# Last low-rank step moved into the first batch's projections, second y_hi ahead of V's copy, and the last two output projections ahead of the tail's feed-forwards

**Profiler page.** The page is one execution under the profiler, slowest core; times in us unless marked ns, Lnnn a source line. Parts: engine busy times, 40 slices in busy tenths (PEclk is TensorE's granted clock), DMA queues, the critical chain, the costliest instruction groups (busy, mean ns, idle before and its releaser), DMA issues.

```text
span 383.8 us, 8643 instructions
## 1 busy us (share of the span) xinstructions
PE 375.2 (98%) x3311; PEld 343.4 (89%) x3311; DVE 286.2 (75%) x579; ACT 194.4 (51%) x376; POOL 83.9 (22%) x134
## 2 busy tenths in 40 slices
PE   8999999999999999999999999999999999999996
PEld 5687888999989999899999999899998999899995
DVE  5878856899558974789558995589747896488674
ACT  4568466636436455445456364365555464563210
POOL 5601220003600063002800036000630014001223
PEclk9999999999999999999999999999999999999999
DMA  6700020000110021000210001100210000100011
GB/s 209 214 8 2 2 58 0 2 2 15 45 56 0 2 53 62 2 2 2 56 56 2 2 14 44 56 0 2 57 56 2 2 0 2 56 0 3 0 56 56
DMA packets 8273, 12.04 MB, mean 31 GB/s; under 512 B 1050, under 2 KB 6960, under 8 KB 8240
## 3 DMA queue, kind: packets, MB, share of 16 engines
q1 hardware_dynamic: 6288, 5.94, 4.6%
q0 software_dynamic: 1536, 4.33, 4.1%
q10 hardware_dynamic: 416, 1.28, 1.0%
HBM read 7.36 MB, written 4.19 MB: 30 GB/s over the span
## 4 chain that ended last, share of the span: by engine, by line
PE 89%; ACT 4%; DVE 3%; DMA 1%; issue 1%; POOL 0%; ACTq 0%; DVEq 0%; POOLq 0%
PE ps L402 83%; PE ps L474 3%; PE ps L437 2%; DMA wts<-in_wqkv 1%; ACT k_group L820 1%; DVE wts L1122 1%; ACT q_group L820 1%; ACT wo_hi L820 0%; ACT st_hi L820 0%; DVE st L1023 0%; ACT y_hi L820 0%; PE ps L442 0%; DVE y_lo L1059 0%; ACT at_hi L820 0%; POOL emb L328 0%
## 5 line engine op out<-in xcount | busy, mean ns | idle before, releaser
L1122 DVE TENSOR_TENSOR wts<-ps,cst 128x512 f32<-128x512 f32 x128 | 86.1, 687 | 22.6 <-PE ps L402 21.2
L402 PE MATMUL ps<-wo_hi,at_hi 128*128 128x256 f32 x256 | 73.5, 287 | 0.0
L402 PE MATMUL ps<-wo_lo,at_hi 128*128 128x256 f32 x256 | 72.2, 282 | 0.0
L402 PE MATMUL ps<-wo_hi,at_lo 128*128 128x256 f32 x256 | 71.9, 281 | 0.0
L354 POOL TENSOR_TENSOR ln_ve<-ln_mv,cst 128x2 f32<-128x2 f32 (+1 forms) x33 | 6.6, 199 | 281.8 <-DVE ln_mv L1052 262.0
L402 PE MATMUL ps<-wqkv_hi,y_hi 128*128 128x352 f32 x192 | 64.9, 338 | 0.8 <-DVE y_lo L1059 0.8
L402 PE MATMUL ps<-wqkv_lo,y_hi 128*128 128x352 f32 x192 | 61.9, 322 | 0.0
L402 PE MATMUL ps<-wqkv_hi,y_lo 128*128 128x352 f32 x192 | 61.8, 322 | 0.0
L402 PE MATMUL ps<-wts,V 128*64 128x128 f32 x1024 | 60.4, 275 | 0.0
L402 PEld LDWEIGHTS ps<-wts,V 128*64 128x64 f32 x1024 | 55.5, 137 | 2.9 <-issue 0.2
L820 ACT ACTIVATE at_hi<-ps 128x512 fp32r<-128x512 f32 x64 | 38.1, 598 | 39.2 <-PE ps L402 39.2
(11 more groups left out here) (96 smaller groups left out, 614.3 us busy)
## 6 DMA issues: line engine op xcount, KB each, us to landing
out_h<-outb SPq DMA_DIRECT2D x7, 512.0 KB, 2.8
wts<-in_wqkv ACTq DMA_DIRECT2D x1, 1056.0 KB, 5.5
outb<-in_wo SPq DMA_DIRECT2D x1, 1024.0 KB, 8.3
emb<-in_table,idx_cur POOLq DMA_INDIRECT x28, 2.8
raw_ff<-in_wff SPq DMA_DIRECT2D x1, 256.0 KB, 3.0
out_h<-outb SPq DMA_DIRECT2D x1, 256.0 KB, 2.1
out_h<-outb SPq DMA_DIRECT2D x2, 128.0 KB, 1.7
cst<-in_consts ACTq DMA_DIRECT2D x1, 198.5 KB, 2.8
```

What stands on the lines that cost most here:

```text
L402: return nc.tensor.matmul(*args, skip_group_check=True, **kw)
L1122: tt(wts[:, c % 2, g * HG:(g + 1) * HG, :], scores_ps(b, n), causal.unsqueeze(1).to_broadcast([P, HG, P]), ALU.mult).then_inc(s_wts, 1)
```

**Timings so far.**

| what | value |
|---|---|
| time of the profiled execution | 385.68 us |
| its span | 383.8 us |
| PE busy (matmuls) | 375.2 us, 98% |
| DVE busy | 286.2 us, 75% |
| ACT busy | 194.4 us, 51% |
| POOL busy | 83.9 us, 22% |
| chain that ended last, by engine | PE 89%, ACT 4%, DVE 3%, DMA 1%, issue 1% |
| PE idle ahead of qkv matmuls, waiting for DVE y_lo | 0.8 us |
| mean granted TensorE clock | 1.0 of full |

**Computes.**

```python
h = W[x] + einsum('dr,rbs->bsd', lora_B, lora_A[:, x]) * 2.0        # embedding with a low-rank part
# attention on layernorm(h): one q and one k number per head, 64 values per head
q, k = tanh(y @ W_Q) * pi/4, tanh(y @ W_K) * pi/4
num  = cos_q * cumsum(cos_k * V) + sin_q * cumsum(sin_k * V)
den  = cos_q * cumsum(cos_k)     + sin_q * cumsum(sin_k) + 1e-6
h = h + einsum('deh,bthe->btd', W_O, num / den)
# feed-forward on layernorm(h), with a weight built from four factors
w = W + up_aux @ (lora_up @ (lora_down @ down_aux))
h = h + layernorm(h) @ w.T + b
```

**Patch.** On TensorE, `low_rank(2)` (two float32 products 50x128 by 50x256) moves from between `do_lora(nxt, 0)` and `turn_q` of the first batch to between `qkv(b0, 1)` and `qkv(b0, 2)`. On ScalarE, `y_hi` of the first batch's second pair moves ahead of the first copy of V. In the tail both output projections come first, then the transposes of part 1, the feed-forward of part 0, the transposes of part 2, and the feed-forwards of parts 1 and 2. The transposes of part 1 get bank 2 in place of bank 5. VectorE's order in the tail follows: the scale and add of part 0 comes after the y_lo of part 2.

```diff
@@ turned(which, b, pair)
-            return ps[:, 5, :] if is_end(b) else misc
+            return ps[:, (5, 2, 5)[pair], :] if is_end(b) else misc
@@ tensor: start
             qkv(b0, 0)
             turn_y(0, b0, 1)
-            for n in range(1, C):
+            qkv(b0, 1)
+            low_rank(2)
+            for n in range(2, C):
                 qkv(b0, n)
@@ tensor: run(b, first, last)
                     do_lora(nxt, 0)
-                if first:
-                    low_rank(2)
                 turn_q(b)
@@ tensor: tail
             turn_y(1, e, 0)
             out_proj(e, (C - 2) * PAIRS, (C - 1) * PAIRS)
+            out_proj(e, (C - 1) * PAIRS, C * PAIRS)
+            turn_y(1, e, 1)
             ffn(e, 0)
-            turn_y(1, e, 1)
-            out_proj(e, (C - 1) * PAIRS, C * PAIRS)
+            turn_y(1, e, 2)
             pe.wait_ge(*misc_read.pop())
             ffn(e, 1)
-            turn_y(1, e, 2)
             ffn(e, 2)
@@ scalar: start
+            y_hi(0, y1_hi, b0, 1)
             v_copy(b0, 0)
-            y_hi(0, y1_hi, b0, 1)
             v_copy(b0, 1)
@@ vector: tail
             add_attention(e, 1)
             norm_stats(1, h2, (s_h2, done(e, 2, 2)), e, 1)
+            add_attention(e, 2)
             y_lo(1, y2_hi, y2_lo, e, 1)
-            add_ffn(e, 0)
-            add_attention(e, 2)
             norm_stats(1, h2, (s_h2, done(e, 2, 3)), e, 2)
             y_lo(1, y2_hi, y2_lo, e, 2)
+            add_ffn(e, 0)
             add_ffn(e, 1)
             add_ffn(e, 2)
```

**Predicted.** The prediction took TensorE to bound nearly the whole span, with closable gaps only in the first 40 us and last 5 us. Start 0.6 us plus tail 0.3 us made 0.9 us, so 385.0 us, range 384.5 to 385.6.

**Outcome.** Run time stayed within half a per cent, down by 0.29%.

The changed kernel takes 384.85 us (median of 13 runs, 384.53 to 385.12), the kernel before in the same session 385.92 us (385.74 to 386.32). The ratio is 0.9971 with a 95% interval from 0.9963 to 0.998: faster by 1.07 us. The profiled execution took 384.84 us, its span is 383.0 us.

What follows compares the result with a forecast made beforehand.

Steps and rivals of the forecast that it cites:

- the likeliest of its three outcomes: Whole kernel: faster by over 0.2%, chance 0.60; within 0.2% had 0.36 and slower 0.04.
- The step that the low-rank work fills the wait and runs 0.2 us over it: Start, before qkv(b0, 2): the 1.05 us low-rank step fills TensorE's 0.78 us idle time, running perhaps 0.2 us over.
- the earlier y_hi: Start, second pair: it brings y_lo forward, so y_lo no longer ends the wait and qkv(b0, 2) starts about where it did.
- The step that q_rep, not the low-rank step, then holds the q transposes: Start, first batch: q_rep is ready only at 24.73, so the q transposes move from 25.35 to about 24.75, gaining 0.6 us.
- The step that this gain passes whole to the end: From the q transposes: the 0.6 us passes whole to the attention and along TensorE to the end.
- The step that only 0.3 us of the tail's wait reaches the end: Tail: six matmuls cover about 0.75 us of a 0.91 us wait, but VectorE sets the end, leaving 0.3 us off 381.43.
- The feared bunching of the stores: Tail: the three stores come closer together and might cost 0.5 us more than now.
- The prediction's way to a slower kernel: Bunched tail stores cost 0.5 us more and ScalarE's later V copies swallow the start's gain: 386.4 us.

**Why the prediction was nearly right in time, and wrong in the size of the tail.**

The prediction said 385.0 us, 0.6 us from the start and 0.3 us from the tail; 384.85 us was measured beside 385.92 us before, and faster by over 0.2% was the likeliest of its three outcomes.

**Main cause.** Two covered waits on TensorE, of about the same size. In the first batch, the last low-rank step (1.05 us of TensorE ahead of the q transposes) moved into a 0.78 us wait for y_lo: the q transposes start 10.28 us after the first qkv matmul instead of 10.87, 0.59 us earlier. In the tail, six feed-forward matmuls moved into the 0.93 us wait for the last y_hi and y_lo, of which 0.22 us are left: the stretch from the last batch's first y transposes to the last scale-and-add went from 11.39 to 10.67 us, 0.72 us shorter, of which the stores give back 0.1 us. That is 1.2 us in the traces and 1.07 us in the times (the two profiled spans differ by 0.8 us, as the first qkv matmul came 0.37 us later after the change). The low-rank move alone measured 0.71 us less, all the tail's edits alone 0.78 us less, each with an interval of about 0.35 us either side; that they add up to more than 1.07 us is within these intervals.

**The step that the low-rank work fills the wait and runs 0.2 us over it: right.** qkv 2 starts 0.22 us later after the first qkv (3.59 against 3.37), and the wait is gone. The prediction gave the earlier y_hi a part in this. That failed: with the low-rank step moved and y_hi left where it was, no wait is left either. y_hi moved alone cut the wait only from 0.78 to 0.44 us and changed nothing measurable, 386.03 beside 386.09 us.

**The step that q_rep, not the low-rank step, then holds the q transposes, for a gain of 0.6 us and not 1.05: right.** The trace shows TensorE waiting 0.40 us for q_rep there, and 0.59 us gained.

**The step that this gain passes whole to the end: right from the q transposes on.** From the first batch's q transposes to the last batch's first y transposes it takes 344.69 us before and 344.70 us after. In front of the q transposes a gather can take the gain back: with only the start's edits, VectorE waited 0.73 us for the second batch's rows in the profiled execution, the q transposes came only 0.06 us earlier after the first qkv than before, and the kernel measured 0.42 us less, with an interval from 0 to 1.1 us. The prediction did not see this gather, as in the trace before nothing waited for it. With the tail's edits alone VectorE waited 0.3 us for it too, so it is not brought by the change.

**The step that only 0.3 us of the tail's wait reaches the end: wrong in size.** The prediction had TensorE's wait covered by 0.75 us, close to the 0.71 us that came (0.93 us to 0.22 us). But it expected the scale-and-adds that now stand behind the last y_lo (0.87 us and 0.48 us ahead of the last one) to make VectorE set the end, and kept 0.3 us of the cover. The trace shows 0.72 us. The last y_lo starts 0.74 us earlier after the last batch's first y transposes (8.67 us against 9.41), and from there to the end of the last scale-and-add it takes 2.00 us against 1.98. Four scale-and-adds behind the last y_lo cost 0.02 us more than two, because TensorE's last six matmuls run at the same time: they end at 379.96, and the last scale-and-add starts at about 380.02. Which of the two engines holds it can't be told from that; neither keeps back more than a few hundredths. The block of four also takes 1.65 us, where the prediction's rows add up to 0.87 + 0.48 + 0.48 = 1.83 us. That the covered wait is the whole cause of the tail's gain was tested: with the last transposes put behind the feed-forward of part 1 again, the wait of 0.93 us came back and the stretch was 11.38 us, at 385.74 us beside 386.22.

**The feared bunching of the stores: there, but small.** The three stores are issued within 1.40 us where before they were spread over 4.92 us, and the end of the span is 2.5 us behind the last scale-and-add instead of 2.4. The prediction's way to a slower kernel was that this cost 0.5 us.

**What to carry to other kernels.**

Where one engine is busy nearly all the time, look for its few waits and for work in its own queue that stands on a later critical chain and already has its operands: moving that work into the wait is worth the smaller of the wait and what the next releaser allows (0.59 of 1.05 us here). Operations that are pushed behind the last operand cost only what they take beyond the other engine's work behind the same operand (0.02 us for two more scale-and-adds here); and a queue of small operations is priced by a block of them run back to back, not by the sum of single ones. When a wait is covered, check which transfer was landing just behind it, as it may become the next limit.

**What the runs showed of the hardware.**

A 1 MB load and an indirect gather that run at the same time slow each other: together the load took 8.5 us to land and the five gathers in that stretch a median of 6.1 us; with the load started behind the gathers they took 5.1 and 2.8 us. The issuing engines were different (the load's from SyncE, the gathers' from GpSimd). The Trainium skill, "DMA: Bandwidth & Descriptors", section "Issuing engines are not separate DMA queues", says that transfers from different issuing engines end up on the same 16 DMA engines and interleave there; these landing times agree.

Scale-and-adds of 128x256 on VectorE, 0.48 us when one ran by itself, took 1.65 us for four in a row: each starts about 0.39 us after the one ahead of it, (1.65 - 0.48) / 3, and so overlaps its end.
